# One chunk of the attention's context product in float16 parts, wide expert rows fetched over four turns, and a reordered beginning

**Profile.** The page is one execution under the profiler, slowest core; times in us unless marked ns, Lnnn a source line. Parts: engine busy times, 40 slices in busy tenths (PEclk is TensorE's granted clock), DMA queues, the critical chain, the costliest instruction groups (busy, mean ns, idle before and its releaser), DMA issues.

```text
span 337.8 us, 7329 instructions
## 1 busy us (share of the span) xinstructions
PE 329.6 (98%) x2136; PEld 137.7 (41%) x2136; DVE 266.3 (79%) x471; ACT 254.5 (75%) x496; POOL 155.2 (46%) x163
## 2 busy tenths in 40 slices
PE   6999999999999999999999999999999999999995
PEld 2333432333444344444434344444343434343553
DVE  6989898776777888888888887978788887846553
ACT  1579876677877878787979788787878787777772
POOL 6303320364554556555664647273736374614210
PEclk9999999999999999999999999999999999999999
DMA  4600420235335436353535344445443444534403
GB/s 106 227 17 1 82 45 2 40 84 95 96 65 125 96 83 135 81 116 86 124 93 115 87 112 106 109 93 125 93 112 87 114 100 119 123 108 111 99 0 93
DMA packets 76490, 31.29 MB, mean 93 GB/s; under 512 B 65766, under 2 KB 74216, under 8 KB 76344
## 3 DMA queue, kind: packets, MB, share of 16 engines
q1 hardware_dynamic: 74420, 28.36, 36.2%
q0 software_dynamic: 320, 2.38, 2.0%
q10 hardware_dynamic: 1732, 0.33, 0.4%
HBM read 2.68 MB, written 4.46 MB: 21 GB/s over the span
## 4 chain that ended last, share of the span: by engine, by line
PE 89%; DVE 3%; issue 2%; ACT 2%; SPq 2%; DMA 1%; DVEq 0%; ACTq 0%
PE ps_o L707 32%; PE ps_s L623 25%; PE ps_a L735 3%; PE ps_c L770 3%; PE ps_c L715 3%; PE ps_c L587 2%; PE ps_a L753 2%; PE ps_a L756 2%; PE ps_b L756 2%; PE ps_b L753 2%; PE ps_b L754 2%; PE ps_a L754 2%; PE ps_o L632 2%; PE ps_a L632 1%; ACT probs L947 1%
## 5 line engine op out<-in xcount | busy, mean ns | idle before, releaser
L967 ACT ACTIVATE probs<-ps_s 128x1024 f32<-128x1024 f32 x128 | 130.4, 1035 | 10.8 <-PE ps_s L623 8.3
L707 PE MATMUL ps_o<-probs,xn 128*64 128x512 f32 x512 | 118.0, 599 | 0.0
L623 PE MATMUL ps_s<-lo_hi,hi_lo 64*128 64x512 f16 x256 | 76.7, 378 | 0.0
L623 PE MATMUL ps_s<-hi_lo,lo_hi 64*128 64x512 f16 x256 | 75.8, 378 | 0.0
L527 POOL TENSOR_TENSOR lnstat<-lnstat,minus_half 128x8 f32<-128x8 f32 x31 | 60.6, 1956 | 2.4
L707 PEld LDWEIGHTS ps_o<-probs,xn 128*64 128x64 f32 x512 | 33.5, 136 | 66.7 <-issue 59.5
L1289 DVE SCALAR_TENSOR_TENSOR h_lo<-h,h_hi 128x512 f16<-128x512 f32 x56 | 48.4, 864 | 5.8
L533 POOL TENSOR_TENSOR hl<-xn,hl 128x512 f16<-128x512 f32 x16 | 18.5, 1158 | 67.1 <-DVE hl L1265 67.1
L623 PE MATMUL ps_s<-hi_lo 64*128 64x512 f16 x128 | 48.1, 376 | 0.0
L623 PE MATMUL ps_s<-lo_hi 64*128 64x512 f16 x128 | 48.1, 376 | 0.0
L1284 DVE TENSOR_SCALAR h_hi<-h 128x512 f16<-128x512 f32 x56 | 29.9, 534 | 15.8 <-ACT h L990 15.8
(11 more groups left out here) (213 smaller groups left out, 592.6 us busy)
## 6 DMA issues: line engine op xcount, KB each, us to landing
wsel<-table SPq DMA_DIRECT2D x56, 129.0 KB, 2.0
lo_hi<-hi_lo SPq DMA_DIRECT2D x32, 128.0 KB, 2.3
out_h<-y_out SPq DMA_DIRECT2D x15, 256.0 KB, 2.6
stage<-in_experts POOLq DMA_DIRECT2D x1, 2064.0 KB, 7.8
wide<-stage SPq DMA_DIRECT2D x8, 129.0 KB, 2.0
hi_lo<-hl SPq DMA_TRANSPOSE x16, 3.1
yn_t<-hl SPq DMA_TRANSPOSE x15, 3.1
y_turned<-y_part SPq DMA_TRANSPOSE x12, 3.1
```

Of the source, the lines that this page charges most:

```text
L623: m = pe.matmul(ps_s[:, c % 2, f * HALF:(f + 1) * HALF], keys[f][:, c * P:(c + 1) * P], queries[f][:, f * HALF:(f + 1) * HALF], start=(n = ...
L707: m = pe.matmul(ps_o[f * D:(f + 1) * D, :], xn[:, q, c * D:(c + 1) * D], probs[:, c, f * HALF:(f + 1) * HALF], start=(c == 0), stop=(c == ...
L967: act.activation(probs[:, c, :], ps_s[:, c % 2, :], ACT.Exp, scale=float(D) ** -0.5, accum_out=denom[:, q, c:c + 1]).then_inc(s_exp, 1)
```

**Starting point.**

- runs: 340.15 us median (339.98 to 341.53)
- the profiled execution: 340.0 us, span 337.8 us
- TensorE busy: 329.6 us (98%)
- VectorE busy: 266.3 us (79%)
- ScalarE busy: 254.5 us (75%)
- GpSimd busy: 155.2 us (46%)
- share of the chain that ended last: TensorE 89%, VectorE 3%, ScalarE 2%
- granted TensorE clock: 0.999

**Task.**

```python
# B, T, D, H = 16, 1024, 64, 128; 64 groups of 256 tokens, each routed to one of 16 experts
s = x / 127.5 - 1                               # feats: |s| in all 64 places
h = feats @ W1 + b1
h = gelu(layernorm(h) * ln_g + ln_b) @ W2 + b2  # [B, T, 64]
n = layernorm(h)
h = h + softmax(n @ n.T / 8) @ n                # per sequence
m = layernorm(h)
a = relu(m @ Wi.T + bi)                         # 64 -> 128
for l in range(2):
    a = relu(a @ Ws[l].T + bs[l] + a @ Wr[l, e].T + br[l, e] + a)   # e: the group's expert
h = h + a @ Wo.T + bo
```

**Change tried.** From batch 3 to batch 14, chunk 4 of the context product is made of three float16 terms: ScalarE rounds the chunk of `probs` to `probs_part[:, 0]`, VectorE subtracts to get `probs_part[:, 1]`, and TensorE multiplies them with the parts of `xn` that `hl` already holds (now with two buffers). It is the last of the late chunks. The copy of the context out of PSUM goes from VectorE to ScalarE; ScalarE's `square` and VectorE's `squares` change places in their turns. The wide rows are fetched two groups a turn in four turns; batch 12 ends like those before it, without TensorE's transposes, and more turns stand outside the loop. At the beginning two VectorE products sum as they go, GpSimd makes `ln_g`'s rows before the variance is done, batch 2's hidden layer gets a place of its own, keep-awake matmuls move or go, and a second piece of the expert table comes before the steps.

```diff
-        MAIN_LOOP = (4, B - 3, B)
+        MAIN_LOOP = (4, B - 7, B)
+        def hidden_place(b):
+            if b < 2 * EXPANDED:
+                return (ps_s[:, 0, :], ps_s[:, 1, :], ps_bc[:, :], ps_s[:, 0, :])[b]
+            return ps_s[:, b % 2, :]
...
+        def in_parts(i, c):
+            return c == SPLIT_CHUNK and not (isinstance(i, int) and (i < FIRST_SPLIT or i == B1))
...
# sync engine
-                sp.wait_ge(s_out, 5 * n + 5)
-                for g in range(NG):
+                sp.wait_ge(s_out, 5 * n + 4)
+                for g in groups:
...
                     turned(i + 1, 1 - q)
+                if isinstance(i, int) and B - 5 <= i < B1:
+                    n, half = divmod(i - (B - 5), 2)
+                    select_wide(n, B1 - n, (2 * half, 2 * half + 1))
                 if later:
                     swap(i + 1, 1 - q)
-                if isinstance(i, int) and i == B1:
-                    select_wide(0, B1)
...
-                if isinstance(i, int) and i == B2:
-                    select_wide(1, B2)
...
# GpSimd
-            pool.wait_ge(s_load["rows"], 32)
-            pool.dma_start(staging[:, 0:E], experts).then_inc(s_load["table"], 16)
-            pool.dma_start(shared_sb[:, 0, :], shared).then_inc(s_load["table"], 16)
...
+            pool.wait_ge(s_load["rows"], 16)
+            pool.dma_start(staging[:, 0:E], experts).then_inc(s_load["table"], 16)
+            pool.dma_start(shared_sb[:, 0, :], shared).then_inc(s_load["table"], 16)
-            pool.wait_ge(s_prep, PREP_VAR)
+            pool.wait_ge(s_prep, PREP_COV)
...
# TensorE
-            keep_awake(22, ps_c[:, :])
+            keep_awake(14, ps_c[:, :])
...
-            keep_awake(5, ps_c[:, :])
+            keep_awake(10, ps_c[:, :])
...
+                if u == 0:
+                    hidden_expanded(0, (0, 1))
+                    pe.wait_ge(s_gw_rows, 2)
+                    hidden_expanded(1, (0,))
                 if u == 1:
-                    project(1, 0)
+                    wait(pe, s_gelu, 1)
+                    hidden_expanded(1, (1,))
...
-                if u == 0:
-                    keep_awake(4, ps_c[:, :])
...
-                if u == 1:
-                    h_transposes(2, 0)
-                    keep_awake(2, ps_c[:, :])
...
+            LATE = (5, 6, 7, SPLIT_CHUNK)
...
+            def context_in_parts(i, q, c, last):
+                wait(pe, s_p_lo, i - FIRST_SPLIT + 1)
+                for n, (x_part, p_part) in enumerate(((0, 0), (1, 0), (0, 1))):
+                    for f in range(2):
+                        m = pe.matmul(ps_o[f * D:(f + 1) * D, :], hl[:, q, c, x_part * D:(x_part + 1) * D],
+                                      probs_part[:, p_part, f * HALF:(f + 1) * HALF],
+                                      start=False, stop=(last and n == 2))
+                m.then_inc(s_pv, 1)
...
-                if isinstance(i, int) and i == B1:
-                    y_transposes(B - 4, ps_c)
...
# ScalarE
-                    wait(act, s_pv, 8 * (i - 1) + c + 1)
+                    wait(act, s_pv, 8 * (i - 1) + (c + 1 if c < NT // 2 else NT))
...
+            def ctx_out(b):
+                wait(act, s_pv, 8 * (b + 1))
+                wait(act, s_ctxt, b)
+                act.activation(ctx_t[:, :], ps_o[:, :], ACT.Identity).then_inc(s_ctx, 1)
+
+            def probs_high(i):
+                wait(act, s_exp, 8 * i + SPLIT_CHUNK + 1)
+                act.activation(probs_part[:, 0, :], probs[:, SPLIT_CHUNK, :], ACT.Identity).then_inc(s_p_hi, 1)
...
                     exps(i, q, 0)
-                if has(2) and not begun:
-                    square(n1, xsq, i + 2)
+                if has(-1):
+                    ctx_out(i - 1)
                 if has(-2):
                     inner_relus(i - 2)
                 if has(0):
                     exps(i, q, 1)
+                if has(2) and not begun:
+                    square(n1, xsq, i + 2)
...
                     exps(i, q, 2)
+                if has(0) and in_parts(i, SPLIT_CHUNK):
+                    probs_high(i)
...
+            ctx_out(B1)
             inner_relus(B2)
...
# VectorE
-            step(dve.tensor_tensor(fold2[:, 0:2, :], fold[:, 0:2, :], fold[:, 0:1, :].to_broadcast([P, 2, H]),
-                                   ALU.mult))
-            step(dve.tensor_reduce(stat[:, 4:6], fold2[:, 0:2, :], AX.X, ALU.add))
+            for n in range(2):
+                step(dve.scalar_tensor_tensor(fold2[:, n, :], fold[:, n, :], 1.0, fold[:, 0, :], ALU.mult, ALU.mult,
+                                              accum_out=stat[:, 4 + n:5 + n]), chained=(n == 1))
...
             experts_to_table(0)
+            experts_to_table(CHUNK)
...
-                    experts_to_table(CHUNK)
...
             def norm_x(b, q):
+                wait(dve, s_pv, 8 * (b - 1))
...
-            def ctx_out(b):
-                wait(dve, s_pv, 8 * (b + 1))
-                wait(dve, s_ctxt, b)
-                dve.tensor_copy(ctx_t[:, :], ps_o[:, :]).then_inc(s_ctx, 1)
+            def probs_low(i):
+                wait(dve, s_p_hi, i - FIRST_SPLIT + 1)
+                dve.tensor_tensor(probs_part[:, 1, :], probs[:, SPLIT_CHUNK, :], probs_part[:, 0, :], ALU.subtract)\
+                   .then_inc(s_p_lo, 1)
...
                     norm_y(i - 1)
-                if has(-3) and not (isinstance(i, int) and i == B1):
+                if has(0) and in_parts(i, SPLIT_CHUNK):
+                    probs_low(i)
+                if has(-3):
                     split_y(i - 3)
...
-            result(B - 4, Q2, ps_c[:, :], batch(h_all, B - 4))
-            ctx_out(B1)
             attended(B1, Q1)
+            result_turned(B - 4, Q2)
```

More of the change, by code:

```diff
@@ L22 @@
+import itertools
 import math
@@ L53 @@
 GW_STEPS = 1 + 4 + 2 + 2
-PREP_VAR = 15
-PREP_PARTS = 22
+PREP_COV = 4
+PREP_VAR = 14
+PREP_PARTS = 21
 BIAS = PARTS * H
@@ L60 @@
 LAYER_SCALE = W_SCALE * H_SCALE
+SPLIT_CHUNK = 4
+FIRST_SPLIT = 3
 WI_SCALE = 64.0
@@ L96, in tower @@
         h3_end = at("h3_end", [P, T], F32, 24 * T)
+        probs_part = at("probs_part", [P, 2, T], F16, 28 * T)
         rows_x = at("rows_x", [P, EXPANDED, PARTS * 2, NG, P], F16, 8 * T)
@@ L170, in tower @@
         y_t_end = xsq
-        hl = sb("hl", [P, NT, 2 * D], F16)
+        hl = sb("hl", [P, 2, NT, 2 * D], F16)
         hi_lo = sb("hi_lo", [P, 2, T], F16)
@@ L197, in tower @@
         ps_a = ctx.enter_context(nc.psum_tensor("ps_a", [P, HALF], F32))
-        ps_b = ctx.enter_context(nc.psum_tensor("ps_b", [P, HALF], F32))
-        ps_c = ctx.enter_context(nc.psum_tensor("ps_c", [P, HALF], F32))
+        ps_bc = ctx.enter_context(nc.psum_tensor("ps_bc", [P, T], F32))
+        ps_b, ps_c = ps_bc[:, 0:HALF], ps_bc[:, HALF:T]
         hid = (ps_o, ps_a)
@@ L205, in tower @@
         scratch = nc.dram_tensor("mlp_rows", [ROWS, B * T], F16, kind="Internal").ap()
-        s_load = {k: sem(f"s_load_{k}") for k in ("w1", "rows", "x", "x_pool", "w2", "ln_b", "route", "ffn", "table")}
+        s_load = {k: sem(f"s_load_{k}") for k in ("w1", "rows", "mask", "x", "x_pool", "w2", "ln_b", "route", "ffn", "table")}
         s_ident = sem("s_ident")
@@ L244, in tower @@
         s_pv = sem("s_pv")
+        s_p_hi = sem("s_p_hi")
+        s_p_lo = sem("s_p_lo")
         s_ctx = sem("s_ctx")
@@ L384, in _ @@
             sp.dma_start(b1_sb[:, :], b1).then_inc(s_load["w1"], 16)
-            sp.dma_start(mask_sb[:, :, :], row_mask).then_inc(s_load["rows"], 16)
+            sp.dma_start(mask_sb[:, :, :], row_mask).then_inc(s_load["mask"], 16)
             sp.dma_start(w2_sb[:, :], w2).then_inc(s_load["w2"], 16)
@@ L400, in turned @@
                 sp.dma_start_transpose(hi_lo[:, q, :].rearrange("p (k t) -> p k t", t=P),
-                                       hl[:, :, :].rearrange("p k d -> p (k d)")).then_inc(s_hilo[q], 16)
+                                       hl[:, q, :, :].rearrange("p k d -> p (k d)")).then_inc(s_hilo[q], 16)
             def swap(b, q):
@@ L435, in store, with select_wide @@
                              tiles(y_out[:, q, :])).then_inc(s_store[q], 16)
-            def select_wide(n, b):
-                sp.wait_ge(s_out, 5 * n + 5)
-                for g in range(NG):
+            def select_wide(n, b, groups):
+                sp.wait_ge(s_out, 5 * n + 4)
+                for g in groups:
                     e = sp.value_load(route_e[0:1, bass.ds(b * NG + g, 1)], min_val=0, max_val=E)
@@ L470, in _ @@
             pipeline(sp, turn, *MAIN_LOOP)
+            turned_out(B - 4)
             store(B - 4, Q2)
@@ L500, in step @@
                 pool.wait_ge(s_gw, steps[0])
-            pool.wait_ge(s_load["rows"], 32)
-            pool.dma_start(staging[:, 0:E], experts).then_inc(s_load["table"], 16)
-            pool.dma_start(shared_sb[:, 0, :], shared).then_inc(s_load["table"], 16)
             pool.memset(mask16[:, :, :], 0.0).then_inc(s_gw, 1)
             steps[0] += 1
+            pool.wait_ge(s_load["mask"], 16)
```

(81 more changed lines are left out.)

**Forecast.** The prediction took TensorE to bound the main loop's turns. From 340.15 us it subtracted 2.3 (turns), 1.3 (beginning) and 0.6 (end) to reach 335.9; a few tenths of new waits gave 336.3, range 333.8 to 340.3.

**Outcome.** Run time went down by 1.6%.

The kernel after takes 335.46 us (median of six runs, 334.98 to 335.87); the kernel before took 340.92 in its runs beside it (six, 339.98 to 341.78). The ratio is 0.9843, 95% interval 0.982 to 0.9865. The profiled execution took 334.98 us, with a span of 333.2 where the one of before had 337.8: the two traces differ by 4.6 us.

The account below looks back on a forecast made before the run.

Parts of the forecast that it names:

- the turns: Main loop, batches 3 to 14: taking work from TensorE shortens twelve turns, 2.3 us in all.
- the beginning: Before the main loop: earlier hidden layer and shorter sums, less what VectorE gives back, gain 1.3 us.
- the end: Last turns: four transposes leave TensorE (0.59 us) and wide rows no longer hold up the queue; 0.6 us gained.
- new waits: Whole kernel: a few tenths of a microsecond added, taking the forecast from 335.9 to 336.3 us.
- The main cause: Main loop: TensorE, busy for all 17.60 us, is the limit, so a turn shortens by what is taken from it.
- The size: Main loop: one chunk costs about 0.70 us in three float16 terms against 0.895 in float32, saving 0.195 a turn.
- The load of the other engines: Main loop: ScalarE comes to about 16.0 and VectorE to 15.4 of 17.4 us; both fit, ScalarE with little room.
- the rival: In twelve turns ScalarE's chain becomes the limit; each grows by 0.25 us, giving about 342.2 us; slower was given 0.10.
- The step that failed: Beginning: ScalarE waits 1.57 us for the third batch's hidden layer, which now is made early; part of 1.3 us gained.
- shorter sums: Beginning, on VectorE before the third batch's hidden layer: they save a few tenths of a microsecond.
- the giving back by VectorE: Beginning: VectorE, 31.50 of 35 us busy, gives part back as a second table piece precedes the first h_t; unsized.

**Why the prediction was right in its time, and where a step failed.**

The prediction said 336.3 us, between 333.8 and 340.3, from a sum that started at 340.15; the kernel after took 335.46, beside 340.92 for the kernel before. It put 2.3 us into the turns, 1.3 into the beginning, 0.6 into the end, and allowed some tenths for new waits. Between the two traces, 4.6 us apart, the shorter product in twelve turns brought 2.52, the beginning 1.09, the transposes at the end 0.59, and waits that went away 0.37.

The main cause is the one it named first. TensorE sets the turn: in the kernel before it was busy for all 17.60 us of one. One chunk of the context product in three float16 terms takes 0.65 us on it, where float32 takes 0.895, and the turn fell from 17.59 to 17.38. With that chunk alone put back to float32 every turn went back to 17.59 us and the kernel took 337.69 us instead of 335.46, although the copy was still on ScalarE. The Trainium skill, "FP8 and Floating Point Precision", section "TensorE Precision Notes", says that true float32 takes four passes through the array. The trace agrees: 0.895 us for four passes and 0.65 for three are 0.224 and 0.217 a pass.

The size was a little low: 0.195 us a turn was taken from the scores, where two chunks of three terms cost 1.40; the turn gave 0.21, and twelve of them 2.52.

The load of the other engines was met in kind and missed in size. ScalarE was put at 16.0 us a turn and has 15.6: the copy costs it 0.60 and the rounding 1.12, but the records of instructions that stand back to back overlap (where the rounding was done twice, the second starts at 167.31 us, 0.17 before the record of the first ends). VectorE was put at 15.4 and has 14.3 in the mean of eleven turns (12.9 to 15.6): the subtraction took 1.2 instead of 1.4, and the operation that makes the low part of the routed layers' `h` got shorter, from 864 to 722 ns in the mean. The traces show where: wherever it stood beside no GpSimd operation it took 0.69 us, in both kernels; beside one it took 1.35 to 1.68 us 12 times in the kernel before and twice in the kernel after. So the rival, that ScalarE's chain becomes the limit, was far off. With the rounding done twice ScalarE has 16.33 us a turn, the turn is still 17.38, and the kernel takes 335.73 us.

The step that failed is how the beginning was explained. The prediction took the 1.3 us mainly from ScalarE's wait of 1.57 us for the third batch's hidden layer, which the new order of the first steps makes early, and a few tenths from shorter sums in the preparation (VectorE's work on the tokens ahead of the first hidden layer). The total was near (1.09 by the first context product), but that was luck, since the early hidden layer was not needed for it: with the old order of the steps and the new preparation the first context product started at 47.12 us, against 47.07 with both new and 48.16 in the kernel before. The preparation had made the first hidden layer 1.04 us earlier (12.59 against 13.63), and in the old order that went through whole. Its shorter sums were priced too low: with GpSimd's rows put back behind the variance they still had the parts of the tokens ready at 11.55 us instead of 12.31, 0.76 earlier, and GpSimd's new place, which the prediction gave no price, brought 0.28 more. Nor do the two halves add up. With the preparation old and the steps new the product started at 47.74, with both old at 48.69. The timeline of the kernel after shows why the second half adds little:

```profile
14.57 0.62 DVE L1211 TENSOR_TENSOR shared_sb<-shared_sb,ident 128x128 f32<-128x128 f32 x2 [1.07 <-DMA shared_sb<-in_shared]
...
18.96 0.75 DVE L1249 TENSOR_SCALAR h_t<-ps_o,b_sb 128x512 f32<-128x512 f32 x1
...
19.36 0.40 PE L696 MATMUL ps_s<-mlp_x,mlp_w 32*128 32x512 f16 x4 [0.68 <-DMA mlp_x<-mlp_rows]
...
19.79 2.12 ACT L978 ACTIVATE probs<-ps_s,ln_b_sb 128x1024 f32<-128x1024 f32 x2 [1.48 <-PE ps_s L696]
```

VectorE waits 1.07 us for the table's load, works through two pieces of it, and only then, at 18.96 us, makes the first `h_t`; TensorE's next hidden layer waits for its rows from memory. The 1.57 us that ScalarE no longer waits at the third batch it waits again, 1.48 us, at the fifth. The prediction had the giving back by VectorE in words, but counted it as if it were small.

It had nothing on the transfers, and some of them stand in the way. The change issues the table's two loads 1.08 us later (6.04 and 6.62 us against 4.96 and 5.54). They land 7.8 to 7.9 us after that in both kernels, and VectorE now waits for the second. And the rows that the later batches start from, which pass through memory, gained nothing from being ready early: their writing was issued at 11.30 us instead of 12.34, but it took longer to land. These lines are the slower half of it, in the kernel before and then in the kernel after, in the window from 0 to 24 us (the last number is us from issue to landing):

```profile
mlp_rows<-mr_part ACTq DMA_DIRECT2D x1, 128.0 KB, 2.6
```

```profile
mlp_rows<-mr_part ACTq DMA_DIRECT2D x1, 128.0 KB, 4.1
```

So their reading back began at 15.46 us, later than the 14.94 of the kernel before. The writing now runs while the first of the table's loads, of two megabytes, is still arriving, until 13.8 us, where before it was in by 12.8. No run put the loads back, so it is not shown that they hold the rows up.

At the end the four transposes brought their 0.59 us as said. The wait of about 0.2 us behind the wide rows is gone as well, though one of 0.17 us now stands a turn earlier; no run put the wide rows back alone. The allowance for new waits had the wrong sign on balance: the kernel after has 0.30 us of them in its turns, but 0.67 us of the kernel before's went away.

**What to carry to other kernels.**

Where one engine is busy for all of a turn, price a change by what it takes from that engine, with the cost of the same operation elsewhere in the same trace, and let the other engines fill up: 16.3 of 17.4 us on ScalarE cost nothing here. Before a dependent chain is shortened in two places, ask whether both free the same next wait: here the new preparation alone bought 1.57 us of the 1.62 that it bought together with the new order of the first steps, that order alone bought 0.95, and whichever came second bought only 0.05 (the order) or 0.67 (the preparation). Matmuls that only keep TensorE awake are work in a queue: where the operands behind them came at the old time, the first hidden layer started 0.5 us later behind ten of them than behind five (14.14 to 14.17 us against 13.63; read from the traces, as no run changed their number alone).

**What the runs showed of the hardware.**

VectorE operations got longer beside GpSimd's, whichever end of the preparation they fell on. The same product, in the timeline of the kernel before, where GpSimd worked beside it, and of the kernel after, where it did not:

```profile
10.81 0.71 DVE L1140 TENSOR_TENSOR mr<-tok_a,mr 128x128 f32<-128x128 f32 x1
```

```profile
10.19 0.29 DVE L1187 TENSOR_TENSOR mr<-tok_a,mr 128x128 f32<-128x128 f32 x1
```

And another, which GpSimd's rows now stand beside, in the kernel after and then in the one with only GpSimd's wait put back:

```profile
7.72 0.59 DVE L1174 SCALAR_TENSOR_TENSOR tok_y<-tok_y,stat 128x128 f32<-128x128 f32 x1
```

```profile
7.51 0.35 DVE L1174 SCALAR_TENSOR_TENSOR tok_y<-tok_y,stat 128x128 f32<-128x128 f32 x1
```

So moving GpSimd's rows ahead of the root moved the collision rather than removing it: 0.28 us of the parts' readiness remained, not the 0.83 by which the four operations behind the root got shorter (2.00 us together in the kernel before, 1.17 in the kernel after). The Trainium skill, "SBUF — State Buffer", section "Who interferes with whom", says that a VectorE instruction with two inputs in SBUF contends with a GpSimd instruction that reads it; the four rows agree. GpSimd's operations get longer too: the one that makes the low part of `yn` took 1.21 us in the mean before the change and 1.90 after it, where it stands beside VectorE's new subtraction.

A transpose by DMA can land 1.7 us later in one kernel than in another with the same work around it. In the window from 70 to 86 us, the kernel after and then the one with GpSimd's wait put back (median us from issue to landing):

```profile
hi_lo<-hl SPq DMA_TRANSPOSE x1, 3.1
```

```profile
hi_lo<-hl SPq DMA_TRANSPOSE x1, 4.8
```

It was issued at 75.57 and 75.58 us. TensorE waited 0.38 us for it in turn 3 of the second; five of the six kernels tried had such a wait of 0.38 to 0.49 us there. What decides it was not tried.
